# Third mixture of a four-layer gated network: the fourth group's shared experts run behind the tiles of rows, its tables are built in four pieces, and the last attention's loads are issued later

## What was changed

- Nine of the twelve steps of shared experts stay in the shared stage, now with up to four units each (`UNITS_AT = 4`). The three steps of the fourth group run in `sums_pe`, behind the last tile, with buffers of their own (`late_sg`, `late_h`); its addition to x moves into the first steps of the last attention (`late_y_pe`, `late_y_dve`).
- The tables of tiles are built in four pieces, in steps 5, 6, 6 and 7, and the last group's routing runs one step earlier.
- SyncE issues the first group of tile loads, then the 18 loads of the last attention. The sum loads of groups 2 and 3 wait for the last late down product (`late_s_mm`).
- `l3_setup_dve` moves behind the second late multiplication; the products for the extra keys (`dca_pe`) write B3 and B6 instead of B4 and B5.

```diff
@@ -1329,6 +1329,7 @@
     L2E, L2F, L2S, L2K = 16, 176, 352, 4
     HF = L2F // 2
     SM = 3
+    SHARED = SM * (NS - 1)
     RING = 5
     UNITS = SM + 2 * L2E
     TG = 8
@@ -1443,6 +1450,8 @@
     t_y = tile(WK, 5120, 1024).rearrange("p (n d) -> p n d", n=4)
     s_sg = tile(WK, 4096, 1024).rearrange("p (n c) -> p n c", n=2)
     s_h = tile(WK, 5120, 1024).rearrange("p (n c) -> p n c", n=2)
+    late_sg = tile(R1, 5888, 1024).rearrange("p (n c) -> p n c", n=2)
+    late_h = tile(R1, 6912, 1024).rearrange("p (n c) -> p n c", n=2)
     t_sums = [CTX_FLAT] + [tile(R2, 9216 + 2048 * i, 2048) for i in range(3)]
     raw = tile(R1, 0, RING * 6 * P).rearrange("p (n c) -> p n c", n=RING)
     raw_in = [sig.sem for sig in F1.tile_in[0:RING]]
@@ -1649,11 +1658,11 @@
         dst = l2_s2[0:w, f, :] if e is None else l2_w2[0:w, e, f, :]
         nc.vector.tensor_copy(dst, bank2[0:w, 0:D]).then_inc(prep_dve.sem, 1)
 
-    SHARED = SM * NS
+    UNITS_AT = 4
 
     def unit_at(g, x):
 
-        i = SM + 3 * g + x
+        i = SM + UNITS_AT * g + x
         return i if i < UNITS else None
 
     def shared_y_pe(pe, s, j):
@@ -1676,6 +1685,9 @@
     def shared_pe(pe, F):
         for i in range(SM):
             unit_pe(pe, i, (B4, B5)[i % 2], (B6, B7)[i % 2])
+        r, n = NS - 1, NS * 6 - 1
+        done(pe, F.map_ready, r - 1, 0)
+        tail_pe_y(pe, n, 0)
         pe.wait_ge(prep_act.sem, prep_act.value(0, SM - 1))
         pe.wait_ge(prep_dve.sem, prep_dve.value(0, SM - 1))
 
@@ -1701,70 +1713,121 @@
                     unit_pe(pe, unit_at(g, x), B7, B3)
             if g >= 1:
                 down(g - 1)
-            if unit_at(g, 2) is not None:
-                unit_pe(pe, unit_at(g, 2), B7, B3)
-            r, n = NS - 1, NS * 6 - 1
+            for x in range(2, UNITS_AT):
+                if unit_at(g, x) is not None:
+                    unit_pe(pe, unit_at(g, x), B7, B3)
             if g == 0:
-                done(pe, F.map_ready, r - 1, 0)
-            if g in (0, 1):
-                tail_pe_y(pe, n, g)
-            if g == 2:
+                tail_pe_y(pe, n, 1)
+            if g == 1:
                 for k in range(KD):
                     tail_pe_xn(pe, n, k)
+            if g == 2:
+                router_logits(pe, F.r, r, B6)
             if g == 3:
-                router_logits(pe, F.r, r, B6)
+                router_turn(pe, F.r, r, B6)
             if g == 4:
-                router_turn(pe, F.r, r, B6)
+                route_places(pe, F, r, B6)
             if g == 5:
-                route_places(pe, F, r, B6)
-            if g == 6:
                 route_total(pe, F, r, B6)
             if g >= SM + 1 and g % SM != 0:
                 shared_y_pe(pe, g // SM - 1, g % SM - 1)
         down(SHARED - 1)
-        done(pe, yt_ready, NS * 7 - 1, 1)
-        done(pe, y_added, NS * 7 - 2, 1)
+        done(pe, yt_ready, NS * 7 - 2, 1)
+        done(pe, y_added, NS * 7 - 3, 1)
         pe.wait_ge(prep_act.sem, prep_act.value(0, UNITS - 1))
         pe.wait_ge(prep_dve.sem, prep_dve.value(0, UNITS - 1))
         pe.wait_ge(F.tables_ready, 1)
 
+    def late_gate_pe(pe, F, m):
+
+        w = min(P, L2S - m * P)
+        for x, (sig, bank, freed) in enumerate(((F.late_g_mm, B4, F.late_sg_ready), (F.late_u_mm, B5, F.late_h_ready))):
+            done(pe, freed, 0, m - 1)
+            for k in range(KD):
+                last = mm(bank[0:w, :], l2_s13[:, x, k, m * P:m * P + w], XNT[:, k, tok(NS - 1)], k == 0, k == KD - 1)
+            last.then_inc(sig.sem, 1)
+
+    def late_down_pe(pe, F, m):
+
+        w = min(P, L2S - m * P)
+        done(pe, F.late_h_ready, 0, m)
+        for k in range(KD):
+            last = mm(Y[k], l2_s2[0:w, m, k * P:(k + 1) * P], late_h[0:w, m % 2, :], m == 0, m == SM - 1)
+        last.then_inc(F.late_s_mm.sem, 1)
+
+    def late_silu_act(act, F, m):
+
+        w = min(P, L2S - m * P)
+        done(act, F.late_g_mm, 0, m)
+        done(act, F.late_h_ready, 0, m - 2)
+        nc.scalar.activation(late_sg[0:w, m % 2, :], B4[0:w, :], ACT.Silu).then_inc(F.late_sg_ready.sem, 1)
+
+    def late_mult_dve(dve, F, m):
+
+        w = min(P, L2S - m * P)
+        done(dve, F.late_sg_ready, 0, m)
+        done(dve, F.late_u_mm, 0, m)
+        done(dve, F.late_s_mm, 0, m - 2)
+        nc.vector.tensor_tensor(late_h[0:w, m % 2, :], late_sg[0:w, m % 2, :], B5[0:w, :], ALU.mult).then_inc(F.late_h_ready.sem, 1)
+
+    def late_y_pe(pe):
+
+        done(pe, yt_ready, NS * 7 - 1, 1)
+        for j, bank in enumerate((B4, B5)):
+            for t in range(2):
+                for h in range(KD):
+                    last = nc.tensor.transpose(bank[:, t * D + h * P:t * D + (h + 1) * P],
+                                               YT[:, h, (2 * j + t) * P:(2 * j + t + 1) * P], ident[:])
+            last.then_inc(yt_tr.sem, 1)
+
+    def late_y_dve(dve):
+
+        for j, bank in enumerate((B4, B5)):
+            done(dve, yt_tr, NS * 7 - 1, j)
+            x2 = X[:, (NS - 1) * TB + 2 * j:(NS - 1) * TB + 2 * j + 2, :]
+            nc.vector.tensor_tensor(x2, bank.rearrange("p (t d) -> p t d", t=2), x2, ALU.add).then_inc(y_added.sem, 1)
+
+    def out_of_y(act, F, s):
+
+        done(act, yt_tr, NS * 6 + s - 1, 1)
+        if s == NS - 1:
+            done(act, F.late_s_mm, 0, SM - 1)
+        else:
+            done(act, F.s_mm, 0, SM * s + SM - 1)
+        for k in range(KD):
+            nc.scalar.activation(YT[:, k, :], Y[k], ACT.Copy, scale=gates[:, 6:7]).then_inc(yt_ready.sem, 1)
+
     def shared_act(act, F):
         for i in range(SM):
             unit_act(act, i, (B4, B5)[i % 2])
-
-        def out_of_y(s):
-
-            done(act, yt_tr, NS * 6 + s - 1, 1)
-            done(act, F.s_mm, 0, SM * s + SM - 1)
-            for k in range(KD):
-                nc.scalar.activation(YT[:, k, :], Y[k], ACT.Copy, scale=gates[:, 6:7]).then_inc(yt_ready.sem, 1)
-
         for g in range(SHARED):
             s, m = divmod(g, SM)
             w = min(P, L2S - m * P)
             done(act, F.g_mm, 0, g)
             done(act, F.h_ready, 0, g - 2)
             nc.scalar.activation(s_sg[0:w, g % 2, :], B4[0:w, :], ACT.Silu).then_inc(F.sg_ready.sem, 1)
-            for x in range(3):
+            for x in range(UNITS_AT):
                 if x == 2 and g and m == 0:
-                    out_of_y(s - 1)
+                    out_of_y(act, F, s - 1)
                 if unit_at(g, x) is not None:
                     unit_act(act, unit_at(g, x), B7)
             r, n = NS - 1, NS * 6 - 1
-            if g == 2:
+            if g == 1:
                 for k in range(KD):
                     tail_act(act, n, NS - 1, k)
+            if g == 2:
+                router_out(act, F.r, r, B6)
             if g == 3:
-                router_out(act, F.r, r, B6)
-            if g == 4:
                 router_exp(act, F.r, r)
-        out_of_y(NS - 1)
+        out_of_y(act, F, NS - 2)
 
     def shared_dve(dve, F):
         for i in range(SM):
             unit_dve(dve, i, (B6, B7)[i % 2])
         r, n = NS - 1, NS * 6 - 1
+        tail_dve_add(dve, n, NS - 1, 0)
         link = Chain(dve, F.r.chain, r)
+        table_link = Chain(dve, F.tab_chain, 0)
         for g in range(SHARED):
             s, m = divmod(g, SM)
             w = min(P, L2S - m * P)
@@ -1774,22 +1837,27 @@
             done(dve, F.u_mm, 0, g)
             done(dve, F.s_mm, 0, g - 2)
             nc.vector.tensor_tensor(s_h[0:w, g % 2, :], s_sg[0:w, g % 2, :], B5[0:w, :], ALU.mult).then_inc(F.h_ready.sem, 1)
-            for x in (1, 2):
+            if g == 6:
+                tables_steps(dve, F, table_link)
+            if g == 7:
+                tables_rows(dve, F, table_link)
+            for x in range(1, UNITS_AT):
                 if unit_at(g, x) is not None:
                     unit_dve(dve, unit_at(g, x), B3)
-            if g in (0, 1):
-                tail_dve_add(dve, n, NS - 1, g)
-            if g == 1:
+            if g == 0:
+                tail_dve_add(dve, n, NS - 1, 1)
                 tail_dve_stats(dve, n, NS - 1)
                 tail_dve_norm(dve, n, NS - 1, (F.written, NS - 1))
-            if g == 4:
+            if g == 3:
                 router_sub(dve, F.r, r, link, B6)
                 router_top(dve, F.r, r, link, True)
                 route_choices(dve, F, r, link)
+            if g == 4:
+                route_slots(dve, F, r, B6, link)
             if g == 5:
-                route_slots(dve, F, r, B6, link)
+                tables_need(dve, F, B6, table_link)
             if g == 6:
-                tables(dve, F, B6)
+                tables_first(dve, F, table_link)
             if g >= SM + 1 and g % SM != 0:
                 tail_dve_add(dve, NS * 6 + s - 1, s - 1, g % SM - 1)
 
@@ -1799,10 +1867,9 @@
         tail_pool(pool, NS * 6 - 1)
         route_scatter(pool, F, NS - 1, 0, TB * F.K)
 
-    def tables(dve, F, bank):
+    def tables_need(dve, F, bank, link):
 
         E, T = F.E, F.tiles
```

(83 more changed lines are left out.)

## The computation

```python
x = x + jnp.tanh(g_xattn[2]) * _L2_xattn_ref(_layernorm(x, axis=-1), ctx_1024, ...)
x = x + jnp.tanh(g_ffn[2]) * _L2_ffn_ref(_layernorm(x, axis=-1), L2_ffn_Wg, L2_ffn_W1, L2_ffn_W2, L2_ffn_W3, L2_ffn_W1s, L2_ffn_W2s, L2_ffn_W3s)
x = x + jnp.tanh(g_xattn[3]) * _L3_xattn_ref(_layernorm(x, axis=-1), ctx_1024, ...)

def _moe_forward(hidden_states, Wg, W1, W2, W3, W1s, W2s, W3s):   # 16 experts of 176, top 4, shared of 352
    x = hidden_states.reshape(-1, D)
    shared = jax.nn.silu(x @ W1s.T) * (x @ W3s.T) @ W2s.T
    logits = x @ Wg.T
    probs = jax.nn.softmax(logits.astype(jnp.float32), axis=-1)
    topk_w, sel = jax.lax.top_k(probs, TOP_K)
    combine = jnp.zeros((T, E), x.dtype).at[jnp.arange(T)[:, None], sel].add(topk_w)
    h = jax.nn.silu(jnp.einsum('td,efd->etf', x, W1)) * jnp.einsum('td,efd->etf', x, W3)
    routed = jnp.einsum('etf,edf->td', h * combine.T[:, :, None], W2)
    return (shared + routed).reshape(B, S, D)
```

## Where the time went without the edit

| | |
|---|---|
| time, median of 3 runs | 2506.4 us (2503.22 to 2507.18) |
| the profiled execution's own time | 2504.95 us |
| its span | 2503.2 us, 37539 instructions |
| TensorE busy | 2145.3 us (86%) |
| VectorE busy | 1339.6 us (54%) |
| ScalarE busy | 1134.4 us (45%) |
| GpSimd busy | 963.9 us (39%) |
| granted clock, mean | 0.936 |
| chain that ended last | PE 30%, DVE 7%, issue 7%, DMA 4%, POOL 3%, ACT 3% |

### One profiled run, no edit

The page is one execution under the profiler, slowest core; times in us unless marked ns, Lnnn a source line. Parts: engine busy times, 40 slices in busy tenths (PEclk is TensorE's granted clock), DMA queues, the critical chain, the costliest instruction groups (busy, mean ns, idle before and its releaser), DMA issues.

```text
span 2503.2 us, 37539 instructions
## 1 busy us (share of the span) xinstructions
PE 2145.3 (86%) x11277; PEld 1489.8 (60%) x11277; DVE 1339.6 (54%) x3670; ACT 1134.4 (45%) x3508; POOL 963.9 (39%) x879
## 2 busy tenths in 40 slices
PE   5999999868898886987999999988999678886683
PEld 4566666846666663654666656544666456664572
DVE  2545545467777754345555555424333577885234
ACT  3444444335455554344666555422333256663221
POOL 1111211023343443553444545322455411446674
PEclk8999999989999998998999999989999779997797
DMA  9999400200000022560000000043566504324598
GB/s 353 358 350 345 126 1 1 69 1 1 1 19 1 19 68 55 92 150 19 1 1 1 23 15 26 12 135 114 100 104 104 117 13 119 101 86 124 131 191 195
DMA packets 223567, 233.93 MB, mean 93 GB/s; under 512 B 35803, under 2 KB 215267, under 8 KB 222604
## 3 DMA queue, kind: packets, MB, share of 16 engines
q1 hardware_dynamic: 186124, 183.40, 24.3%
q0 software_dynamic: 37248, 48.14, 10.6%
HBM read 95.60 MB, written 143.85 MB: 96 GB/s over the span
## 4 chain that ended last, share of the span: by engine, by line
PE 30%; DVE 7%; issue 7%; DMA 4%; POOL 3%; ACT 3%; SPq 1%; POOLq 0%; DVEq 0%; ACTq 0%
PE ps L129 24%; DMA moe_sum<-work 2%; POOL f_rows L2963 1%; PE ps L552 1%; PE ps L578 1%; ACT work L2562 1%; PE ps L1867 1%; PE ps L1882 1%; POOL moe_sum L3060 1%; DVE n_mx L2649 1%; PE ps L404 0%; ACT work L633 0%; POOL rk L435 0%; PE ps L1632 0%; SPq L2933 0%
## 5 line engine op out<-in xcount | busy, mean ns | idle before, releaser
L129 PE MATMUL ps<-weights,work 128*128 128x126 f32 (+6 forms) x3188 | 629.6, 333 | 39.0 <-ACT weights L2571 23.0
L129 PEld LDWEIGHTS ps<-weights,work 128*128 128x128 f32 (+2 forms) x3188 | 452.4, 195 | 98.3 <-issue 57.0
L129 PE MATMUL ps<-work,weights 128*128 128x512 f32 (+3 forms) x1408 | 486.3, 470 | 3.1 <-ACT work L642 3.1
L129 PE MATMUL ps<-xn_T,weights 128*128 128x512 f32 (+5 forms) x960 | 362.4, 511 | 18.7 <-DVE qvar L697 8.4
L129 PEld LDWEIGHTS ps<-work,weights 128*128 128x128 f32 (+2 forms) x1408 | 215.6, 187 | 87.1 <-issue 75.8
L1945 POOL DMA_INDIRECT f_sum<-work x120 | 185.3, 1544 | 192.0 <-ACT work L1906 159.9
L717 POOL TENSOR_TENSOR work<-work,rinv 128x512 f32<-128x512 f32 x128 | 133.2, 1041 | 295.0 <-DVE rinv L668 272.9
L129 PEld LDWEIGHTS ps<-xn_T,weights 128*128 128x128 f32 (+3 forms) x960 | 151.8, 192 | 116.2 <-issue 96.6
L1013 POOL TENSOR_TENSOR work<-weights,head_sel 128x512 f32<-128x512 f32 x128 | 134.4, 1054 | 224.5 <-PE ps L129 198.4
L963 ACT ACTIVATE work<-ps,n_negm 128x128 f32<-128x128 f32 x512 | 145.2, 371 | 144.7 <-DVE n_negm L990 141.8
L2963 POOL DMA_INDIRECT f_rows<-ctx,weights x128 | 124.6, 974 | 160.2 <-DVEq L3052 102.4
(11 more groups left out here) (327 smaller groups left out, 3616.3 us busy)
## 6 DMA issues: line engine op xcount, KB each, us to landing
f_rows<-weights SPq DMA_DIRECT2D x25, 2176.0 KB, 19.6
work<-f_rows SPq DMA_DIRECT2D x120, 136.0 KB, 2.5
weights<-in_L_ffn_gate_up_proj SPq DMA_DIRECT2D x29, 384.0 KB, 4.7
f_rows<-weights SPq DMA_DIRECT2D x4, 2592.0 KB, 24.5
work<-f_rows SPq DMA_DIRECT2D x64, 162.0 KB, 3.2
f_sum<-weights SPq DMA_DIRECT2D x4, 2176.0 KB, 15.9
weights<-in_L_ffn_W SPq DMA_DIRECT2D x96, 88.0 KB
moe_sum<-weights SPq DMA_DIRECT2D x3, 2176.0 KB, 18.0
```

The costliest lines, as they stand in the source:

```text
L129: return nc.tensor.matmul(out, lhsT, rhs, start=start, stop=stop, skip_group_check=True)
```

## Timing with the edit

Change in run time: -0.27%.

The changed kernel takes 2499.99 us (median; 2489.09 to 2510.53) against 2506.66 us before (2498.5 to 2512.16). The ratio is 0.9973, with a 95% interval of 0.9964 to 0.9982: faster by 0.27%, some 6.7 us.

What follows compares the result with a forecast made beforehand. TensorE was taken to set the pace before the tiles, and loads waiting for the last late down product to hold the last attention; -22 + 14 + 1.5 = -6.5 us gave 2499.5 us, range 2488 to 2509.

Steps and rivals of the forecast that it cites:

- a gain of 22 us ahead of the last attention: Before the tiles: shared stage shorter by about 15 us, plus 7 us from the hole in which TensorE worked little.
- a loss of about 15.5 us behind the tiles: Behind the tiles: 14 us lost before the last attention starts, and 1.5 us of late addition on VectorE.
- The shared stage shortens by about 15 us: Shared stage: moved passes save 15.5 us, transposes 1.2 us, tables in pieces 4 us; fourth-unit handovers cost 6 us.
- The hole gives 7 us: Ahead of the tiles: most of the hole where TensorE worked 1.33 of 8 us goes, as tile loads come first; 7 us.
- The tables in pieces give back 4 us: Shared stage: building the tables in pieces returns about 4 us of the 6.11 us TensorE waited behind them.
- The fourth unit of a step costs 0.74 us eight times, 6 us: Shared stage: the fourth unit follows the third in the same banks with no product between; eight handovers cost 6 us.
- The tiles stay as they are: Tiles: claimed to be left unchanged by the change.
- The tail grows by 14 us: Behind the tiles: last late down product ends at 26.5 us, sums and bias need 9 us more; attention starts at 36 us.
- some 22 us: Tail before the change: from TensorE's start at 1971.2 until the bias had landed at 1992.4 and the last attention could start.
- The late addition costs VectorE 1.5 us at the start of the attention: First steps of the last attention: the fourth group's late addition to x adds 1.5 us to VectorE.
- less busy time of 16.7 us: Shared stage: TensorE work moved out, nine passes of four matmuls at about 15.5 us and transposes at 1.2 us.

## Review

### Why the prediction was right

The change made the kernel 0.27% faster (2499.99 us against 2506.66 us, ratio 0.9973, 0.9964 to 0.9982), and the main cause is the order of the loads on SyncE's queue: the first tile loads now stand ahead of eighteen loads that nobody needs yet. With this reordering alone the kernel took 0.9974 of the time before (0.9965 to 0.9983); the whole change without it took 1.0020 (1.0003 to 1.0036). The move of the fourth group's shared experts, the largest part of the diff, does not carry the gain: the kernel with the new order and the tables in pieces, but without the move, took 0.9967 (0.9955 to 0.9979), no more than with it.

Below, the shared stage runs from the first turn of raw weights to the first tile, and the tail from the first turn of a shared result behind the tiles to the turn of the router weights, with which the last attention begins.

I had forecast 2499.5 us as a gain of 22 us ahead of the last attention and a loss of about 15.5 us behind the tiles. Point by point:

- The shared stage shortens by about 15 us, and the hole ahead of the tiles gives 7 more: the stage took 116.7 us before and 96.8 us after, so 19.9 of the 22 us. Inside it, TensorE's busy time fell by 17.0 us (97.8 to 80.8), where I had 16.7. That this is so close is chance in part: by the clock that was granted, the same work of before took 95.4 and 98.1 us in two other kernels, and the work of after 78.7 and 81.5 us.
- The hole gives 7 us: too large. The wait of 6.67 us for the first tile's load did end, but the first tile then waits 1.87 us for ScalarE to take the last shared result out of its bank. The gain was 4.8 us. The wait for ScalarE had been hidden under the load's.
- The tables in pieces give back 4 us: when they were split in the kernel with the new order, TensorE's wait of 6.1 us became 2.06 us and, a step later, 0.38 us, 3.7 us in all.
- The fourth unit of a step costs 0.74 us eight times, 6 us: TensorE waited 5.5 us, in eight waits, on ScalarE's copies, most of them 0.60 us and one 1.29 us, where ScalarE had first to take out a shared result. In this the copying engine was ScalarE and not VectorE.
- The tiles stay as they are: 215.3 and 215.1 us.
- The tail grows by 14 us: too small, 15.9 us measured. The last late down product, which I had put at 26.5 us into the tail, ended at 27.1 us, and the bias, put at 36 us, landed at 37.1 us. The rest of the miss is a reading: I set these 36 us against "some 22 us" of before, but the bias had landed there after 21.2 us (1971.2 to 1992.4), and 22.1 us is the first product behind it. With like ends the forecast's own term is nearly 15 us. The loads behind the late product had been sized from the pace of six sum loads in a row; four of them took 2.0 us to issue, much less than at that pace, and the bias then landed 7.3 us after its own issue.
- The late addition costs VectorE 1.5 us at the start of the attention: it takes 1.29 us there. From VectorE's first step of the attention to the same step of the next block it was 10.1 to 10.7 us in the four kernels with the late addition and 9.4 to 9.5 us in the three without, so about 1 us. In the time it can't be seen: from the router weights' turn to the end the changed kernel took 509.6 us and the kernel before 510.7 us, and kernels with the same code there as before took 513.0 and 516.6 us.

The places of the gain and of the loss were right, and so was the direction, but that the number came within half a microsecond (6.7 us measured, 4.5 to 9.0 by the interval, against 6.5) is luck in part. The two large misses, some 2 us too much won in the stage and 1.9 us too little lost in the tail, go the same way: with the measured sizes the sum is -19.9 + 15.9 + 1.3, a gain of less than 3 us. In which stretch the other 4 us of the medians lie, one trace of each kernel can't tell.

What the forecast did not say is how little the largest part was worth, though its own terms had it: less busy time of 16.7 us, against 6 us for the fourth units, 14 us in the tail and 1.5 us for the late addition, make the move a loss of 4.8 us, and the gain was to come from the order (7 us) and the pieces (4 us). The traces agree: the move wins 11.7 us in the shared stage (108.6 us with the order and the pieces alone, 96.8 us with all) and loses 16.2 us behind the tiles. Shared stage and tail together took 138.0 us before, 130.1 us with the order alone, 129.6 us with order and pieces, 134.0 us with the whole change and 141.8 us with the change without the order. By the times the loss from the move is not shown, as 0.9967 and 0.9973 are not told apart.

Why the move gains nothing: it takes 16 us of TensorE's work to a place in which TensorE had been idle for 13.7 of 21.3 us, but in which it was not idle for want of work. It waited 5.63 us for VectorE, which had its setup to do first, 6.46 us for the first sum to be added and normalised, and 0.94 us for the bias, and the late work was put into the same chain twice. First, it orders VectorE's setup, the first sum and its statistics around its own multiplications, so that TensorE waits 5.06 us for the third of them: ScalarE had its input ready at 1955.5 us, and VectorE took it up at 1964.4 us, behind the setup, the sum and the statistics. Second, the buffers of the sums 2 and 3 overlay the shared weights, so their loads wait for the last late product, and all that stands behind them on the queue waits too. Moving the bias and the router weights ahead of that wait took 7.1 us off TensorE's start (37.2 to 30.1 us) but only 4.8 us off VectorE's first step, since the extra keys stood on the same queue; with these ahead too, VectorE's step began at 34.1 us instead of 41.0. Before it had been 25.1 us: 6.9 of the 15.9 us are the queue's, and the 9.0 us that are left are put down to the late work by subtraction.

In the kernel with the bias alone moved, the load of the extra keys was issued at 1982.8 us behind four sum loads and landed 8.4 us later. The Trainium skill, DMA: Bandwidth & Descriptors, section "Queues, rings and completion order", says that each DMA engine consumes the descriptors of a ring in their order; the traces are in line with it, as the same three small loads held nobody once they were issued ahead of the sums.

What stays open: by the first VectorE step the kernel with bias and keys moved is 6.9 us ahead of the changed one, and by the end of the attention still 6.2 us (337.0 against 343.2 us into the tail), but its ratio is 0.9969 (0.9955 to 0.9982) against 0.9973. A gain of 6.2 us more, 0.25%, would lie outside this interval. The kernel with the bias alone moved is 3.2 us ahead at the end of the attention, and its time shows none of it either (0.9974). Behind the attention the traces of the two took 207.3 and 207.5 us and that of the changed kernel 203.6 us, with the same code; as this stretch also varied from 203.3 to 208.2 us in three kernels with the tail of before, single traces can't say whether the gain is lost there. Nor was it tried to give the sums 2 and 3 buffers that don't overlay the shared weights, or to put the third late multiplication ahead of the sum and its statistics.

### What to carry to other kernels

Look at a queue that issues in order as at an engine: a load that nobody needs yet, or one that waits for a late product, delays everything behind it, and eighteen small loads held the queue for 10.8 us here. Before moving work into a stretch where an engine is idle, ask what ends that idleness; if it is a chain of other engines and loads, the work joins the chain and is not hidden. And where a change has several parts, add up the forecast's terms by part and time each part alone: here two edits to the order of issue and of small VectorE steps were worth as much as the whole.

### What the runs showed of the hardware

- Executions of the same code differ by more than most of these effects. The stretch up to the first turn of raw weights has the same instructions in all of these kernels, and it took 1639.3 us in the profiled execution of before, 1629.9 us in that of after, and 1632.7 to 1643.6 us in the five experiments. A difference of spans says little on a change of 0.3%; the lengths of the stretches say more: the tiles took 213.9 to 215.3 us in all seven. They differ too where the granted clock does: the shared stage of the changed kernel took 96.8 us, and in two kernels with the same code there 96.6 and 93.9 us, at a granted clock of 0.93, 0.92 and 0.95.
- The clock granted to TensorE at the start of the attention was 0.50 in the first 10 us of before and 0.80 in those of after: 16 TensorE instructions took 6.79 us there before, and 22 took 5.74 us after. TensorE had been busy for 7.59 of 21.30 us ahead of it before, and for 23.56 of 37.21 us after. The other kernels fall in the same two groups: 0.50 in both that have the tail of before, 0.67 to 0.77 in the three with the late work in it. The Trainium skill, TensorE: Matmul & The Clock Gate, section "Part 1: The HAM clock gate (the "warmup" mystery)", has the clock fall to 1.2 GHz when the array is idle and return to 2.4 GHz when it is busy; the 0.50 is that lower level throughout, and the 0.80 a mix of the two.
- The same loads took longer to issue on SyncE's queue when more of them came in a row: the last six of eight sum loads took 7.58 us to issue before (7.00 and 6.74 us in the two other kernels that issue the eight together), and the last four of them 2.02 us when they were issued by themselves, some 20 us behind the first four. What makes the difference was not tried.
